# Sums of squares without TensorE, a clamp cut in five, and paced weight loads in a two-layer kernel

**Profiler page.** How to read it: one execution, slowest core, us unless ns; L and a number is a source line. 1 busy time by engine, 2 the same in 40 slices (tenths; PEclk the granted TensorE clock), 3 DMA queues, 4 the chain that set the end, 5 groups by cost and what they waited for, 6 DMA issues and landing times.

```text
span 341.4 us, 5890 instructions; the slowest of 8 cores (336.1 to 341.4 us)
## 1 busy us (share of the span) xinstructions
PE 313.5 (92%) x2242; PEld 257.6 (75%) x2242; DVE 262.5 (77%) x435; ACT 240.6 (70%) x405; POOL 176.8 (52%) x97
## 2 busy tenths in 40 slices
PE   8969999989988999979889999989997999999994
PEld 3535569977877777669778899878886977687783
DVE  1389659988999999999987899995678456623675
ACT  3666688999999899997998699944524684034411
POOL 1021103999999988989999999831000001000142
PEclk9989999999999999999999999999998999999999
DMA  4950004112121120350061220000999500000000
GB/s 128 275 172 3 0 0 130 57 37 56 38 60 47 50 68 36 93 210 4 31 183 49 49 59 33 0 2 1 260 302 351 221 1 0 2 0 0 2 2 17
DMA packets 10395, 25.85 MB, mean 76 GB/s; under 512 B 2016, under 2 KB 2656, under 8 KB 9600
## 3 DMA queue, kind: packets, MB, share of 16 engines
q1 hardware_dynamic: 10368, 25.48, 23.8%
HBM read 25.28 MB, written 0.20 MB: 75 GB/s over the span
## 4 chain that ended last, share of the span: by engine, by line
PE 42%; POOL 30%; DVE 8%; issue 7%; ACT 6%; DMA 5%; SPq 1%; POOLq 0%; DVEq 0%; ACTq 0%
POOL st_ring L1625 26%; PE ps L783 4%; DMA cx<-in_cx_dram 4%; PE ps L602 4%; PE ps L753 3%; PE ps L949 3%; PE ps L733 3%; PE ps L1131 3%; PE ps L1100 2%; PE ps L666 2%; PE ps L901 2%; ACT dA_ring L1342 1%; PE ps L548 1%; PE ps L634 1%; PE ps L888 1%
## 5 line engine op out<-in xcount | busy, mean ns | idle before, releaser
L1625 POOL TENSOR_TENSOR st_ring<-st_ring,cbc 128x2048 f32<-128x2048 f32 x31 | 141.1, 4559 | 4.9 <-DVE st_ring L1821 3.4
L1353 ACT ACTIVATE sw<-uT,bct 128x512 f32<-128x512 f32 x120 | 85.4, 711 | 9.4 <-PE ps L733 7.9
L1342 ACT ACTIVATE dA_ring<-dt_,aneg 128x512 f32<-128x512 f32 x128 | 90.3, 710 | 0.0
L1821 DVE TENSOR_TENSOR_SCAN st_ring<-dA_ring,carry,ps 128x512 f32<-128x512 f32 x64 | 78.2, 1268 | 6.1 <-ACT dA_ring L1342 2.7
L733 PE MATMUL ps<-first,sw 128*128 128x128 f32 x480 | 73.2, 275 | 5.8 <-DVE st_ring L1821 3.2
L1821 DVE TENSOR_TENSOR_SCAN st_ring<-dA_ring,ps 128x512 f32<-128x512 f32 x64 | 74.4, 1205 | 4.9 <-ACT dA_ring L1342 2.2
L753 PE MATMUL ps<-first,st_ring 128*128 128x128 f32 x480 | 70.7, 274 | 2.6 <-POOL st_ring L1625 2.6
L733 PEld LDWEIGHTS ps<-first,sw 128*128 128x128 f32 x480 | 55.1, 142 | 10.7 <-DVE st_ring L1821 6.5
L753 PEld LDWEIGHTS ps<-first,st_ring 128*128 128x128 f32 x480 | 56.6, 143 | 8.2 <-issue 4.5
L1664 POOL TENSOR_TENSOR g<-hT,g 128x512 f16<-128x512 f32 (+1 forms) x6 | 6.7, 1117 | 43.2 <-DVE g L2165 43.2
L1655 POOL TENSOR_TENSOR ks<-kk,wkt 128x512 f32<-128x512 f32 x1 | 1.6, 1567 | 45.5 <-ACT wkt L1503 45.5
(11 more groups left out here) (355 smaller groups left out, 490.6 us busy)
## 6 DMA issues: line engine op xcount, KB each, us to landing
cbc<-c_rows SPq DMA_DIRECT2D x31, 256.0 KB, 3.2
w<-in_w_dram SPq DMA_DIRECT2D x3, 1600.0 KB, 22.5
wmix<-in_win_dram SPq DMA_DIRECT2D x2, 512.0 KB, 12.4
wg<-in_wg_dram SPq DMA_DIRECT2D x1, 1024.0 KB, 7.9
wu<-in_wu_dram SPq DMA_DIRECT2D x1, 1024.0 KB, 12.7
wd<-in_wd_dram SPq DMA_DIRECT2D x1, 1024.0 KB, 14.8
dt_<-in_wcol_dram SPq DMA_DIRECT2D x1, 768.0 KB, 6.7
uT<-in_wcol_dram SPq DMA_DIRECT2D x1, 768.0 KB, 8.2
```

The lines of the kernel that those rows point to most:

```text
L1342: A(dA_ring[:, i % (2 * EC), :], dt_[:, j, half(th)], ACT.Exp, scale=aneg[:, n, j:j + 1])\
L1353: ins = A(sw[:, k % 2, c, :], uT[:, th * HC + c, :], ACT.Copy, scale=bct[:, th * HC + c, n:n + 1])
L1625: tt(states, states, over(cbc[:, k % RING, :].unsqueeze(1), [P, EC, HT]), ALU.mult).then_inc(s["cmul_done"], 1)
L1821: V.tensor_tensor_scan(st_ring[:, r, j, :], dA_ring[:, i % (2 * EC), :], ps[:, 4 + i % 3, :], first, ALU.mult, ALU.add).then_inc(s["scan_d ...
```

**Old kernel.**

- time, median of 3 runs: 342.7 us (340.94 to 354.62)
- the profiled execution: time: 343.29 us
- the profiled execution: span, cores: 341.4 us on the slowest, 336.1 to 341.4 us
- granted TensorE clock, mean per core: 0.987 to 0.995
- busy PE / VectorE / ScalarE / GpSimd: 313.5 / 262.5 / 240.6 / 176.8 us
- chain that ended last, by engine: PE 42%, GpSimd 30%, VectorE 8%, ScalarE 6%, DMA 5%

**Computes.**

```
mod = (silu(c) @ wmod) -> sa, ca, ga, sb, cb, gb      (gates: sign kept, at least 0.25 in size)
layer 0:  h = layernorm(x) * (1 + ca) + sa
          x = x + ga * mamba(h)            state scan over time, E = 512 channels, N = 16 states
          h = layernorm(x) * (1 + cb) + sb
          x = x + gb * (h @ weight.T + 16 * lora of the top 2 of E experts)
layer 1:  h = layernorm(x) * (1 + ca) + sa
          h_in = norm1_w * h * rsqrt(mean(h * h) + 1e-6)      # RMS norm: the sums of squares
          q, k, v, o, i, f = h_in @ (wq, wk, wv, w_og, w_ig, w_fg)
          x = x + ga * (mlstm with 8 heads, then x1 = h + h_out @ w_out, then a gated MLP, FF = 1024)
          h = layernorm(x) * (1 + cb) + sb
          x = x + gb * (shared MLP + top 2 of 16 experts)
```

**Patch.** The squares of the keys' input are no longer summed by TensorE. GpSimd builds the modulated input by tokens (rows of shift and scale, computed by two new matmuls in the scan at tiles 76 and 78 and copied by ScalarE), and ScalarE squares each chunk with an accumulated sum. The own chunk's root is picked out of the eight chunks' roots by VectorE. In ScalarE's order both early key inputs stand ahead of the late half's layernorm root. The dense matmuls of layer 0's feed-forward part are issued by chunks, the first ahead of the late transposes and the second behind them. GpSimd's clamp is cut into its five operations, one in each of steps 12 to 16, and two of the three gated weights move behind the scan. SyncE's first half loads are put in another order, and layer 1's later weights are loaded one piece after another, each issued when the one before has landed. Some groups of idle matmuls (keep_warm) have other counts. Left out of the diff below are declarations, the table of signals, and changed semaphore counts.

```diff
@@ -49,6 +49,7 @@
 CAP = 15.0
+CLAMP = 12
 LATE_BC = 8
@@ -59,6 +60,7 @@
 X_TILES = 98, 104
+ROWS = 76, 78
 COLUMNS = 106
...
@@ -268,7 +273,7 @@
         FIRST_SUM, LAG = 16, 13
-        V_BANKS = (6, 7, 4, 2)
+        V_BANKS = (1, 7, 4, 2)
         X_BANKS = (2, 3, 0, 1)
...
@@ -466,13 +470,6 @@
             load(wdt, "wdt", "ld_mix")
-            sp.dma_start(win[:, :, E:], d["win"][:, :, E:]).then_inc(s["ld_wing"], 16)
-            for k in range(KC):
-                sp.dma_start(wgate0[k], d["wgate"][0][:, k, :]).then_inc(s["ld_mod"], 16)
-            load(wo0[:], "wo0", "ld_ffn0")
-            load(wf0[:], "wf0", "ld_ffn0")
-            load(wlb[:], "wlb", "ld_ffn0")
-            load(small1[:], "norm_w", "ld_ffn0")
@@ -491,7 +488,18 @@
             store_c(0)
-            for k in range(NS):
+            for k in range(RING):
+                spread_c(k)
+            for k in range(KC):
+                sp.dma_start(wgate0[k], d["wgate"][0][:, k, :]).then_inc(s["ld_mod"], 16)
+            sp.dma_start(win[:, :, E:], d["win"][:, :, E:]).then_inc(s["ld_wing"], 16)
+            for k in range(RING, NS // 2):
+                spread_c(k)
+            load(wo0[:], "wo0", "ld_ffn0")
+            load(wf0[:], "wf0", "ld_ffn0")
+            load(wlb[:], "wlb", "ld_ffn0")
+            load(small1[:], "norm_w", "ld_ffn0")
+            for k in range(NS // 2, NS):
                 spread_c(k)
@@ -518,11 +526,30 @@
             load(wout1[:], "wout1", "ld_own")
-            load(wg[:], "wg", "ld_gateup")
-            load(wu[:], "wu", "ld_gateup")
-            load(wd[:], "wd", "ld_down")
-            for dst, name in ((wg1, "wg1"), (w1, "w1"), (w3, "w3"), (w2, "w2"), (selx, "selx")):
-                load(dst[:], name, "ld_moe")
+            sp.wait_ge(s["ld_own"], 3 * 16)
+            def load_next(dst, src, signal, count):
+                sp.dma_start(dst, src).then_inc(s[signal], 16)
+                sp.wait_ge(s[signal], 16 * count)
+            for n, (w, name) in enumerate(((wg, "wg"), (wu, "wu"))):
+                for k in range(KC):
+                    load_next(w[:, k, :], d[name][:, k, :], "ld_gateup", KC * n + k + 1)
+            for n in range(2):
+                f = slice(n * FC // 2, (n + 1) * FC // 2)
+                load_next(wd[:, f, :], d["wd"][:, f, :], "ld_down", n + 1)
+            load_next(wg1[:], d["wg1"], "ld_moe", 1)
+            for n, (w, name) in enumerate(((w1, "w1"), (w3, "w3"))):
+                for k in range(KC):
+                    for half in range(2):
+                        cols = slice(half * IC * P // 2, (half + 1) * IC * P // 2)
+                        load_next(w[:, k, cols], d[name][:, k, cols], "ld_moe", 2 + 4 * n + 2 * k + half)
+            for n in range(5):
+                load_next(w2[:, 5 * n:5 * n + 5, :], d["w2"][:, 5 * n:5 * n + 5, :], "ld_moe", 10 + n)
+            for n in range(2):
+                rows = slice(n * RC // 2, (n + 1) * RC // 2)
+                load_next(selx[:, rows, :], d["selx"][:, rows, :], "ld_moe", 15 + n)
@@ -586,7 +613,11 @@
             pe.wait_ge(s["constants_set"], 4)
-            keep_warm(24, 0)
+            keep_warm(13, 0)
+            pe.wait_ge(s["ld_cx"], 16)
+            keep_warm(4, 0)
+            pe.wait_ge(s["ld_x0"], 16)
+            keep_warm(9, 0)
             pe.wait_ge(s["c_silu"], 1)
...
@@ -817,11 +848,18 @@
                     c_transpose(1, 7)
+                if i in ROWS:
+                    k = ROWS.index(i)
+                    if k == 0:
+                        pe.wait_ge(s["ld_col"], 32)
+                        pe.wait_ge(s["gate_out"], TC)
+                    last = mm(ps[:, 7, :], scb[:, 1, k, :], wcol2[k][:, 1], start=k == 0, stop=k == KC - 1)
+                    if k:
+                        last.then_inc(s["mod_mm"], 1)
                 if COLUMNS <= i < COLUMNS + 6 * KC:
                     n = i - COLUMNS
                     if n == 0:
                         pe.wait_ge(s["x_ready"], 2)
-                        pe.wait_ge(s["ld_col"], 32)
                     last = mod_column(7, [w[:, n // 4] for w in wcol2], n % 4, int(n >= 2 * KC), n)
...
@@ -894,11 +932,11 @@
-            def dense(pair):
-                clear(X_BANKS[pair])
-                for c in (2 * pair, 2 * pair + 1):
-                    for k in range(KC):
-                        mm(chunk_out(c), hT[:, k, c * P:(c + 1) * P], wf0[:, k, 0:D], start=False, stop=False)
+            def dense(c):
+                if c % 2 == 0:
+                    clear(X_BANKS[c // 2])
+                for k in range(KC):
+                    mm(chunk_out(c), hT[:, k, c * P:(c + 1) * P], wf0[:, k, 0:D], start=False, stop=False)
@@ -919,28 +957,26 @@
             pe.wait_ge(s["x_ready"], 4)
+            pe.wait_ge(s["w_gated"], 3)
             dense(0)
             ln_pair_transpose(1)
             ln_pair_transpose(0)
+            dense(1)
             for n, pair in enumerate((1, 0)):
                 pe.wait_ge(s["ln_h"], 2 + 2 * KC + n)
                 for c in (HC + 2 * pair, HC + 2 * pair + 1):
                     last = ranks_and_logits(c)
             last.then_inc(s["f0_mm"], 1)
             lora_transpose(0)
-            dense(1)
+            dense(2)
+            dense(3)
             lora(0)
-            dense(2)
+            dense(4)
+            dense(5)
             lora_transpose(1)
-            dense(3)
+            dense(6)
+            dense(7)
             lora(1)
-            def square_sum(c):
-                for k in range(KC):
-                    last = mm(ps[:, 1, D + c:D + c + 1], sq[:, k, c * P:(c + 1) * P], ones[:, 0:1],
-                              start=k == 0, stop=k == KC - 1)
-                return last
@@ -958,7 +994,7 @@
             ln_transpose(2, 4, 0)
-            keep_warm(4, 6)
+            keep_warm(6, 6)
@@ -966,30 +1002,16 @@
             ln_transpose(2, 4, 1)
-            pe.wait_ge(s["sq_ready"], KC)
             pe.wait_ge(s["x_ready"], TC)
-            for c in range(HC):
-                last = square_sum(c)
-            last.then_inc(s["ss_mm"], 1)
+            values(0)
             pe.wait_ge(s["ln_h"], 11)
             for c in range(HC, TC):
                 last = keys_and_gates(c, 2 + c // 2)
             last.then_inc(s["kz_mm"], 1)
-            pe.wait_ge(s["sq_ready"], 2 * KC)
-            pe.wait_ge(s["rms_sd"], 1)
-            for c in range(HC, TC):
-                last = square_sum(c)
-            last.then_inc(s["ss_mm"], 1)
             pe.wait_ge(s["own_norm"], 1)
-            for b in (7, 0):
-                for k in range(KC):
-                    last = nc.tensor.transpose(ps[:, b, k * P:(k + 1) * P], xno[:, k * P:(k + 1) * P], ident)
+            for k in range(KC):
+                last = nc.tensor.transpose(ps[:, 0, k * P:(k + 1) * P], xno[:, k * P:(k + 1) * P], ident)
             last.then_inc(s["own_T"], 1)
-            values(0)
-            pe.wait_ge(s["sq_own"], KC)
-            pe.wait_ge(s["rms_sd"], 2)
-            square_sum(TC).then_inc(s["ss_mm"], 1)
             pe.wait_ge(s["own_h"], 2 * KC)
...
@@ -1115,7 +1137,7 @@
             keep_warm(3, 4)
-            pe.wait_ge(s["ld_moe"], 5 * 16)
+            pe.wait_ge(s["ld_moe"], 16 * 16)
             pe.wait_ge(s["ln4_h"], 1)
...
@@ -1430,8 +1456,8 @@
             def root_mean_square(n, cols):
-                act.wait_ge(s["ss_mm"], n + 1)
-                then(A(rinv[:, 0, cols], ps[:, 1, D + cols.start:D + cols.stop], ACT.Ln, scale=1.0 / D, bias=eps[:, 0:1]))
+                act.wait_ge(s["sq_ready"], cols.stop)
+                then(A(rinv[:, 0, cols], ssum[:, cols], ACT.Ln, scale=1.0 / D, bias=eps[:, 0:1]))
                 A(rinv[:, 1, cols], rinv[:, 0, cols], ACT.Exp, scale=-0.5).then_inc(s["rms_sd"], 1)
@@ -1451,30 +1477,25 @@
-            def squares(th, half):
-                for k in range(KC):
-                    A(sq[:, k, half], ps[:, 4 + k + 2 * th, :], ACT.Square, bias=modc[:, 1, 0, k:k + 1],
-                      scale=modc[:, 1, 1, k:k + 1]).then_inc(s["sq_ready"], 1)
+            def squares(chunks):
+                for c in chunks:
+                    act.wait_ge(s["h_tok"], c + 1)
+                    A(sq_t[:, c, :], sq_t[:, c, :], ACT.Square, accum_out=ssum[:, c:c + 1]).then_inc(s["sq_ready"], 1)
             ln_root(2, 0)
             early_norm(2)
             key_input(0, early, 0)
+            key_input(0, early, 1)
             ln_root(2, 1)
-            key_input(0, early, 1)
-            squares(0, early)
+            squares(range(HC))
+            root_mean_square(0, slice(0, HC))
             key_input(1, late, 0)
             key_input(1, late, 1)
-            root_mean_square(0, slice(0, HC))
-            squares(1, late)
             act.wait_ge(s["tile_var"], 1)
             then(A(sd[:, 0:1], mv[:, 0, 1:2], ACT.Ln, bias=eps[:, 1:2]))
             A(rs[:, 0:1], sd[:, 0:1], ACT.Exp, scale=-0.5).then_inc(s["tile_sd"], 1)
+            squares(range(HC, TC))
```

(84 more changed lines are left out.)

**Forecast.** Three stages were to give time: TensorE as chain in layer 1's keys, nearly always busy ScalarE in the scan, dense waiting for late inputs. Gains of 3.5, 1, 1, 2 and 0.5 sum to 8 us: 342.7 to about 335, range 329 to 343.

**After the run.** The kernel now needs 1.8% more time.

The changed kernel is slower. Its four runs took 346.36 to 348.77 us, median 348.0 us, and the ratio to the kernel before is 1.0176, with a 95% interval of 1.0136 to 1.0215. That is 6 us more, where 8 us less were forecast.

The account below looks back on a forecast made before the run.

Parts of the forecast that it names:

- the two new row matmuls by their work: In the scan, the added rows cost TensorE and ScalarE back an estimated 2 us of the clamp's gain.
- mostly fits into GpSimd's slack: In the scan, one clamp operation per step was claimed to fit mostly into GpSimd's slack; no separate size.
- the sums of squares taken off TensorE: In layer 1's key stage, about 4 us of TensorE's sums go and ScalarE reaches the own root earlier: 3.5 us counted.
- the early keys' wait: In layer 1's key stage, the 1.95 us wait for the second key input shrinks as it precedes the late root: 1 us.
- their clock: Early keys' mean granted clock of 0.72 should stay up through a shorter gap and two more idle matmuls: 1 us.
- hardly hold the chain: In the key stage, GpSimd's 16 operations at 0.73 us last about 12 us, ending near 266 us, about when late keys do.
- ScalarE's idle time around the clamp: In the scan, GpSimd's clamp stopped the ring, leaving ScalarE idle 2.35 of 12 and 3.76 of 20 us: about 6 us.
- the term of 2 us net: In the scan, cutting the clamp gains 2 us after the added rows' cost and with TensorE itself 94% busy.
- Dense matmuls by chunks: Dense matmuls issued by chunks fill the wait for the late inputs: 0.5 us gained.
- The start: At the kernel's start, the reordered first loads and the warm-up were counted as nothing.
- the way to the other side: Paced loads of 8.4 MB end near 330 us, not before the experts at 317; kernel about 350 us; held unlikely.

**Why the prediction was wrong.**

**The main cause is a wait that the forecast did not look for.** I priced the two new row matmuls by their work, 2 us, and never asked when their weights land. They stood at tile 76 of the scan, which TensorE reaches at about 146.5 us on the slowest core, and the weights landed at 152.3 us. TensorE stood for 5.8 us, its granted clock fell to 0.50, and the scan took 179.3 us instead of 172.0 us. With the same matmuls moved to tiles 106 and 108, and nothing else changed but the waits that belong to them, the ratio to the kernel before fell from 1.0176 to 1.0015.

**The clamp made that wait long.** The forecast said that one clamp operation per step "mostly fits into GpSimd's slack". This step failed too. GpSimd was idle for 0.65 to 0.76 us in each of these steps before the change, and a clamp operation takes 1.3 to 2.0 us. So its products came later, and with them the room for the broadcasts of C rows, and the weight load stands behind these in the same queue. Counted from the first store of the C rows, it was issued at 90.1 us before the change and at 92.8 to 95.0 us after it. With the row matmuls late and the clamp back in one piece it was 90.1 to 90.3 us on all eight cores. In the kernel before, the weights landed at 97.7 to 100.5 us by this count, and TensorE reaches tile 76 at 98.6 us. So the early rows alone would have met a wait of 0 to 1.9 us; this is an estimate, and neither that combination nor an earlier place in the queue was run.

**The key stage: right in what was removed, wrong in what was added.** I counted 5.5 us for layer 1's key stage: 3.5 for the sums of squares taken off TensorE, 1 for the early keys' wait, 1 for their clock. The wait fell from 1.95 to 0.34 us and the early keys took 2.20 us instead of 3.87 us at full clock, so these two parts came, and more. The step that failed is that GpSimd's 16 operations "hardly hold the chain". They took 0.72 to 0.91 us each, near the estimate, and ended at 270.3 us, where 266 us were estimated and the scan ended 3.6 us later. But while they ran, VectorE's six sums for the own chunk took 0.94 us each instead of 0.47 us. ScalarE and TensorE waited for VectorE, TensorE's clock fell to 0.76, and the stage from ScalarE's table load behind the keys to the first expert matmul grew by 1.5 to 3.3 us. The stage from the scan's end to that table load gained 2.6 us on the slowest core (0.9 us where it had lasted 47.7 us, on three cores), so the two stages together gained nothing there. With the row matmuls moved, the later loads issued together and GpSimd's 16 operations left out, the kernel took 334.7 us; with them in, the row matmuls moved and the loads in pieces, it took 341.5 us. That run takes GpSimd out of the chain as well, so VectorE's longer operations are the larger part by the trace only.

**The idle time around the clamp: too dear.** I read 6 us of ScalarE's idle time around the clamp and counted 2 us for cutting it, net of the row matmuls. With the row matmuls late, putting the clamp back in one piece (and two gated weights back into the scan) made the scan 0.9 us longer. The idle time was real, but most of it did not reach the end of the scan: GpSimd worked off its backlog at 4.6 us a step before the last steps. Against the 0.9 us stand 1.7 us that the scan took more than before the change with the clamp whole and the row matmuls waiting for nothing, so the term of 2 us net was 0.8 us the other way.

**Dense matmuls by chunks: nothing.** From the scan's end to the last residual addition it took 32.8 us before and 33.0 us after, where I had 0.5 us less.

**The start: counted as nothing, worth 3 us on the latest core.** The C rows were stored at 46.3 to 51.6 us before, by core, and at 46.6 to 48.6 us after. On three of the four cores that were late before, TensorE had waited 2.3 to 2.6 us for normalized tokens, and its granted clock from 16 to 30 us was 0.88. No run separated the order of the loads from the idle matmuls.

**The pacing, named as the way to the other side.** The forecast had the later weights, loaded piece after piece, end near 330 us if each megabyte took 7.9 us. The 22 pieces took 73.6 us, 8.8 us a megabyte with almost nothing between them, and ended at 320.7 us. TensorE was ready for the experts 1.8 us earlier. This was not what made the kernel slower. With these weights issued together again, and the row matmuls still at tile 76, the ratio was 1.0156, against 1.0176 with the pieces, which is no difference that can be told.

**What to carry to other kernels.**

When work is put into an engine's queue at an earlier place, look up when each of its inputs lands, not only what the work costs. Then look whether another part of the same change moves that landing: here clamp operations of 1.3 to 2.0 us, one to a step with 0.7 us of idle time, held back a load in another queue by 2.7 us and more. One late load stopped TensorE, VectorE and ScalarE one after the other, and after 5.8 us TensorE came back at the lower clock. GpSimd standing idle is not free capacity while VectorE works on tensors in SBUF on the path: price the move by the longer VectorE operations too. And a backlog that is worked off before the end of a long loop is not worth the idle time that it shows.

**What the runs showed of the hardware.**

VectorE's operation with two inputs in SBUF took 0.945 us beside GpSimd and 0.472 us without it, and the one-tensor scaling of 128x256 took 0.848 us beside it and 0.349 us without it. GpSimd's own operations of 128x256 took 0.72 to 0.91 us there. After 5.8 us of waiting TensorE ran at a granted clock of 0.50 from 152 to 158 us, so that the two matmul instructions of the first row matmul took 2.08 us together; on the three cores that waited 2.2 to 2.4 us they took 1.12 to 1.13 us.
